# Experts converted early, a row buffer packed by tile, and tile rows loaded by transposing DMAs

## The chip, the cores and the metric

The kernel runs on one core of a Trainium2 chip. The metric is the device time of one execution in microseconds (us), and the median over several runs is what counts. The engines are TensorE (PE in the profile; PEld is its weight load), VectorE (DVE), ScalarE (ACT), GpSimd (POOL) and SyncE (SP), which here issues nearly all DMAs.

## What is computed

Two gated layers on `x` of shape (4, 256, 256), 1024 tokens in all: layer 0 is cross-attention to 64 context tokens and a ternary MLP, layer 1 is an int8-rounded cross-attention and a mixture of experts. Only the last is touched by most of the change. Each token goes to 4 of 16 experts and through a shared MLP:

```python
routing_probs = jax.nn.softmax(x @ gate_w.T, axis=-1)
topk_w, topk_idx = jax.lax.top_k(routing_probs, K)            # K = 4 of E = 16
topk_w = topk_w / topk_w.sum(axis=-1, keepdims=True)
combine = (jax.nn.one_hot(topk_idx, E, dtype=x.dtype) * topk_w[..., None]).sum(1)
shared = _silu_mul(x @ shared_gate_up.T, SI) @ shared_down.T   # SI = 704
shared = shared * jax.nn.sigmoid(x @ shared_gate_vec.T)
def step(acc, ew):                                             # over the 16 experts
    w_gu, w_d, cw = ew
    h = _silu_mul(x @ w_gu.T, I)                               # I = 176
    return (acc + h @ w_d.T * cw[:, None], None)
```

## The kernel before

Tokens are handled in 8 tiles of 128, two tiles for each of 4 batches. Up to the mixture of experts the five engines each walk through the same hand-written list of stages, `ORDER` (a stage name and a batch), and each does its own part of a stage: so the list sets the order on every queue, and semaphores set the times. `we:e` in that list converts expert `e`.

**Expert weights.** float32 products are made from float16 halves: a weight times 256 is rounded to a high part, and what is left is the low part. SP first copies the experts' pieces from one DRAM tensor to another, `wx`, in 86 DMAs, so that each expert is one block of 128 x 1216; then it fills the row buffer with padding rows; then it loads the experts (`load_expert`), the first four after `go_psum`, the next six after the MLP of layer 0, the last six among the shared weights. For experts 0 to 9 ScalarE writes the high part and scales the raw block (`high_expert`, L757 and L760) and POOL subtracts (`low_expert`, L628). For 10 to 15 ScalarE writes the high part and DVE the low one (L1237), both within the loop over the shared MLP.

**Routing.** After the last router product DVE shifts the logits (`route_logits`), ScalarE takes the exponentials (`route_exp`), DVE finds the four experts of each token (`route_top`, mask at L1273) and the combine weights. TensorE counts with triangular and all-one matrices how many tokens stand ahead in each expert (`ranks`, L1624 to L1628, after the second half step of the shared MLP), DVE turns that into row numbers (`route_index`, L1298), and POOL scatters 32 times 128 rows (L663) to the DRAM buffer `xs`. A row is 256 high and 256 low float16 values, the token's number and its 16 combine weights. `xs` holds 1024 rows for each expert, so it has to be filled with padding first (16 x 1152 KB).

**Shared MLP.** 12 half steps (6 chunks of weights by 2 halves of the tokens): TensorE's gate and up products into PSUM banks 0 to 3, ScalarE and DVE between, down products into banks 4 to 7. Then DVE adds the sums to `X` (`base`, L1450), which TensorE waits for.

**Tile loop.** 47 tiles of 128 rows, each of one expert. SP reads a table for the first row of tile `i` and loads it into one of 8 slots (`ld_xs`). In iteration `i` the engines do: TensorE transposes the rows of tile i+2 into PSUM (L1798, four blocks), multiplies gate and up of tile i+1 (L1815 to L1817), transposes the hidden values of tile i-1 (L1827 to L1829) and multiplies down for tile i-2 (L1844 to L1848); ScalarE copies the transposed rows to SBUF (`evac_tokens`, L898), does the silu (L905), scales the output by the combine weights (L920) and rounds the hidden values (L912); DVE takes over the transposed hidden values (L1478), multiplies (L1458), picks the tile's combine weights (L1464, L1465) and subtracts (L1471); POOL adds the output rows to one of three accumulators in DRAM by an indirect DMA (L670), and waits ahead of it for the add three tiles back, as they go to the same accumulator. At the end SP loads the three accumulators, DVE adds them to `X`, and SP stores.

## Time and profile before

| | us |
|---|---|
| median of the 3 runs | 481.09 (479.77 to 481.18) |
| the profiled execution | 481.74 |
| its span on the core | 479.9 |
| TensorE busy | 352.8 |
| VectorE busy | 307.3 |
| ScalarE busy | 244.3 |
| GpSimd busy | 206.5 |

The profile is of one execution. The span is what its trace covers; the execution's own time has 1.8 us around it. The mean granted clock of TensorE was 0.84 of full speed. In rows of the timeline the columns are start, duration, engine, line, operation, tensors and shapes, count, and in brackets the idle time just before it on that engine with what ended it.

### The profile page before, as it was taken

The page shows a single profiled execution, that of the slowest core. Times are in us where ns is not written, and L with a number is a line of the kernel's source. Part 1 is how long each engine was busy: PE and PEld are TensorE (multiplying, and loading weights), DVE is VectorE, ACT ScalarE, POOL GpSimd, SP SyncE. Part 2 cuts the span into 40 slices and gives each one's busy share as a digit, 9 for nine tenths or more (in the row PEclk, how much of TensorE's full clock was granted, in tenths as well). Part 3 has the DMA queues.
Part 4 walks back from the last instruction along what each step waited for, and adds up shares of the span by engine and source line. Part 5 has one row for each costly group of instructions (what it writes and reads, how often), then busy time and mean ns, then how long its engine had stood idle before and what let it go on. Part 6 is the DMA issues. An engine that isn't in the chain of part 4 may idle for free.

```text
span 479.9 us, 8214 instructions
## 1 busy us (share of the span) xinstructions
PE 352.8 (74%) x2268; PEld 242.7 (51%) x2268; DVE 307.3 (64%) x900; ACT 244.3 (51%) x465; POOL 206.5 (43%) x245
## 2 busy tenths in 40 slices
PE   0848997675863446957798868999479999999900
PEld 0536784454742124735567754556356666666500
DVE  2698569497684497987862666886525454555406
ACT  1203343798614985736646552445246666666500
POOL 2732148101053242215444321887507767776730
PEclk9987799976886587859857857999869999999955
DMA  6997676699995101003221420565247878887568
GB/s 204 418 387 196 152 185 157 167 375 372 370 372 185 53 1 53 1 1 105 82 73 53 131 74 12 174 207 213 100 124 124 136 124 138 124 135 102 60 118 276
DMA packets 70523, 75.98 MB, mean 158 GB/s; under 512 B 19792, under 2 KB 65360, under 8 KB 69968
## 3 DMA queue, kind: packets, MB, share of 16 engines
q1 hardware_dynamic: 62176, 64.57, 43.4%
q0 software_dynamic: 8304, 10.88, 14.0%
q8 instruction: 21, 0.34, 0.3%
q14 instruction: 22, 0.18, 0.1%
HBM read 40.42 MB, written 44.45 MB: 177 GB/s over the span
## 4 chain that ended last, share of the span: by engine, by line
SPq 30%; PE 23%; issue 13%; DVE 11%; POOL 10%; ACT 6%; DMA 6%; POOLq 1%; ACTq 0%; DVEq 0%
SPq L447 29%; POOL xs L663 6%; PE ps L1604 3%; DMA early<-wx 2%; POOL acc L670 2%; PE ps L1827 2%; PE ps L1815 2%; DMA acc<-qhl,mid 2%; ACT late L912 1%; PE ps L1817 1%; PE ps L1816 1%; DVE late L1471 1%; PE ps L1844 1%; DMA xhl<-acc 1%; PE ps L1613 1%
## 5 line engine op out<-in xcount | busy, mean ns | idle before, releaser
L670 POOL DMA_INDIRECT acc<-qhl,mid x47 | 72.7, 1547 | 43.5 <-ACT qhl L920 18.9
L663 POOL DMA_INDIRECT xs<-early,mid x32 | 37.8, 1183 | 26.3 <-issue 26.3
L920 ACT ACTIVATE qhl<-ps,wT 128x256 f32<-128x256 f32 x47 | 22.3, 474 | 33.6 <-PE ps L1848 28.8
L1471 DVE TENSOR_TENSOR late<-hT,late 128x176 f16<-128x176 f32 x47 | 16.8, 357 | 31.6 <-ACT late L912 31.6
L898 ACT ACTIVATE late<-ps 128x512 f16<-128x512 f16 x47 | 27.1, 576 | 10.5 <-PE ps L1798 10.5
L1815 PE MATMUL ps<-early,late 128*128 x94 | 30.2, 321 | 0.1
L1816 PE MATMUL ps<-early,late 128*128 x94 | 30.1, 321 | 0.0
L1817 PE MATMUL ps<-early,late 128*128 x94 | 30.1, 320 | 0.0
L1478 DVE COPY late<-ps 128x384 f16<-128x384 f16 x47 | 16.8, 357 | 15.9 <-PE ps L1829 15.9
L1088 DVE TENSOR_REDUCE mx<-ps 128x8 bf16<-128x512 f32 x32 | 20.6, 684 | 8.8 <-PE ps L1564 8.6
L628 POOL TENSOR_TENSOR early<-mid,early 128x1216 f16<-128x1216 f32 x6 | 15.1, 2509 | 24.3 <-ACT mid L760 24.3
L568 POOL TENSOR_SCALAR ve<-mv 128x2 f32<-128x2 f32 x16 | 4.7, 292 | 47.7 <-DVE mv L958 47.5
L628 POOL TENSOR_TENSOR early<-early 128x1216 f16<-128x1216 f32 x4 | 10.0, 2490 | 34.2 <-ACT early L760 34.2
L1798 PE MATMUL ps<-idh,early 128*128 128x128 f16 x188 | 19.0, 225 | 7.5 <-DMA early<-xs 7.5
L1458 DVE SCALAR_TENSOR_TENSOR hT<-ps,hT 128x176 f32<-128x176 f32 x47 | 15.5, 331 | 10.2 <-ACT hT L905 10.2
L1590 PE MATMUL ps<-mT,negs 128*128 128x256 bf16 x64 | 21.2, 331 | 0.0
L876 ACT ACTIVATE qhl<-oo 128x512 f16<-128x512 f32 x12 | 7.6, 630 | 24.7 <-DVE oo L1413 24.7
L1741 PE MATMUL ps<-xhl,PT 128*128 128x512 f16 x48 | 19.2, 400 | 0.7 <-ACT xhl L682 0.7
L1798 PEld LDWEIGHTS ps<-idh,early 128*128 128x128 f16 x188 | 14.8, 100 | 9.3 <-issue 7.2
L1742 PE MATMUL ps<-xhl,PT 128*128 128x512 f16 x48 | 19.0, 396 | 0.0
L912 ACT ACTIVATE late<-hT 128x176 f16<-128x176 f32 x47 | 18.3, 390 | 1.2 <-DVE hT L1458 1.2
L1743 PE MATMUL ps<-xhl,PT 128*128 128x512 f16 x48 | 18.7, 390 | 0.0
(296 smaller groups left out, 1151.2 us busy)
## 6 DMA issues: line engine op xcount, KB each, us to landing
xs<-xhl SPq DMA_DIRECT2D x16, 1152.0 KB, 12.0
mid<-wx SPq DMA_DIRECT2D x12, 608.0 KB, 4.0
early<-xs SPq DMA_DIRECT2D x47, 144.0 KB
acc<-xhl SPq DMA_DIRECT2D x3, 1152.0 KB, 18.5
early<-wx SPq DMA_DIRECT2D x4, 608.0 KB, 6.2
PT<-experts SPq DMA_DIRECT2D x6, 384.0 KB, 4.4
early<-w SPq DMA_DIRECT2D x2, 1024.0 KB, 11.3
wx<-experts SPq DMA_DIRECT2D x8, 256.0 KB, 3.4
```

The costliest lines, as they stand in the source:

```text
L447: sp.dma_start(dst, src).then_inc(s, 16)
L628: gp.tensor_tensor(weights_of(e, 1), raw_of(e), weights_of(e, 0), ALU.subtract).then_inc(we_lo, 1)
L663: gp.indirect_dma_start(xs, bass.IndirectOffsetOnAxis(idx[:, t, k:k + 1], 0), XRi[:, t, :], None, bounds_check=XROWS - 1).then_inc(scat_do ...
L670: gp.indirect_dma_start(acc[i % NACC], bass.IndirectOffsetOnAxis(tok[:, i:i + 1], 0), oev[:, i % 4, :], None, bounds_check=(T + 1) * P - 1 ...
L898: nc.scalar.activation(xT[:, i % 3, :], bank_f16(2 + i % 2)[:, 0:2 * D], ACT.Copy).then_inc(xt_evac, 1)
L912: nc.scalar.activation(h16r[:, i % 3, :, 0], th32[:, i % 3, :], ACT.Copy).then_inc(hh_done, 1)
L920: nc.scalar.activation(oev[:, i % 4, :], ps[:, 6 + i % 2, 0:D], ACT.Copy, scale=cwt[:, i:i + 1]).then_inc(out_evac, 1)
L1471: v.tensor_tensor(h16r[:, i % 3, :, 1], th32[:, i % 3, :], h16r[:, i % 3, :, 0], ALU.subtract).then_inc(hl_done, 1)
L1798: ins = tr(bank_f16(2 + i % 2)[:, j * P:(j + 1) * P], XR[:, i % NXR, j * P:(j + 1) * P], idh[:, :])
L1815: mm(o, x(0, k), w(0, k), start=k == 0, stop=False)
L1816: mm(o, x(1, k), w(0, k), start=False, stop=False)
L1817: ins = mm(o, x(0, k), w(1, k), start=False, stop=k == KC - 1)
```

## The change

- **Experts.** `wx` now holds finished float16 halves. SP loads an expert's raw pieces straight into one of two SBUF blocks (`load_raw`), only the odd 48 rows of the down weights go by way of a small DRAM tensor `wt`; ScalarE (experts 0 to 4 and 9 to 11, stage `ehi`) or POOL itself (the other eight, two more instructions each) scales; POOL subtracts (stage `elo`, now for all 16); SP stores the result to `wx` and later loads all halves into their final place. DVE does none. The stages lie from the first attention on. For the first two chunks of shared weights POOL subtracts in DVE's place.
- **Row buffer.** The padding between experts goes: `xs` has 47 x 128 rows, in tile order, so a tile's first row is known when the program is built. The row number now needs the scan of tile starts, which moves ahead of the scatter; the table of rows goes.
- **Routing.** `route_logits`, `route_exp` and `route_top` are done for 6 tiles early (`rz:0`, `rt:0`) and for 2 at the end; the ranks stand behind the first half step, with the last two tiles' transposes.
- **Tile loop.** SP loads two tiles by one transposing DMA into one of four pair slots, 24 in all; TensorE's transposes and ScalarE's copies go. The token numbers and weights of all tiles come in six DMAs behind the first pair, and DVE works out all combine weights at once after the second tile. In the accumulators a partition's 8 tokens now lie side by side.

The diff, cut to its core:

```diff
-NP = 10
-REG = B * S
-XROWS = E * REG + P
+BY_ACT = (0, 1, 2, 3, 4, 9, 10, 11)
+NXP = NXR // 2
+XROWS = NT * P
...
-            f_tr:2 x1:3 f_up:2 f_rows:3 down:0 we:0 f_act:2 x2:0 f2_tr:1 x_rows:0 f_tr:3 f_up:3 f_stats:2 f_act:3
...
+            ternary q0:1 qb0:1 h_stats:2 max_tr0:0 exp0:0 ehi:0 max0:1 pv0:0 h_stats:3 max_tr0:1 elo:0 o0:0 exp0:1
...
+            f_tr:1 max0:3 f_up:1 f_stats:0 ehi:4 f_act:1 elo:4 f_norm:0 elo:5 pv0:2 f_stats:1 max_tr0:3 f2_rows:0 o0:2 o_tr:2
...
+            lg:2 rz:0 r_rows:3 rt:0 r_tr:3 router:3 xhl:2 lg:3 rz:1 r_lo:3 xhl:3 rt:1"""
...
-            for e in range(E):
-                load(xs[e * REG:(e + 1) * REG, :].rearrange("(t p) n -> p t n", p=P),
-                     pad_row.bitcast(I32).unsqueeze(1).broadcast_to([P, T, ROW // 2]), st_init)
-            load(xs[E * REG:XROWS, :], pad_row.bitcast(I32), st_init)
-
-            def load_expert(e):
-
-                if e >= 2:
-                    sp.wait_ge(*low_of(e - 2))
-                load(raw_of(e), wx[e], ld_we[e % 2])
+                    load(dst[at:at + hi - lo, EB - 2 * D:EB - D], experts[c, lo:hi, KC * 2 * P:WC], ld_we[e % 2])
+                if e == 0:
+                    sp.wait_ge(wt_ready, 16 * (sum(tails) + 1))
+                load(dst[:, EB - D:EB], wt[e], ld_we[e % 2])
+
+            def store_expert(e):
+
+                sp.wait_ge(we_lo, e + 1)
+                load(wx[e], eout[e % 2], st_we[e % 2])
...
-            sp.wait_ge(wx_ready, 16 * wx_loads)
-            sp.wait_ge(go_psum, T)
-            for e in range(4):
-                load_expert(e)
-            sp.wait_ge(squared["rms"], T)
-            sp.wait_ge(f2_psum, T)
-            sp.wait_ge(v_psum, 2 * B)
-            sp.wait_ge(kh_done, 16)
-            sp.wait_ge(kl_done, 16)
-            sp.wait_ge(vblk_done, 6 * B)
...
+            load_raw(0)
+            load_raw(1)
+            for a in range(NACC):
+                load(acc[a].rearrange("(t p) d -> p t d", p=P), zero_row.unsqueeze(1).broadcast_to([P, T + 1, D]), st_init)
+            for e in range(2, E):
+                store_expert(e - 2)
+                load_raw(e)
+                if 2 <= e < 2 + len(xs_parts):
+                    init_rows(*xs_parts[e - 2])
+                if e == 12:
+                    sp.wait_ge(lt_psum, 4 * B)
+                    sp.wait_ge(av_psum, T)
+                    sp.wait_ge(go_psum, T)
+                    load_experts(0, 6)
+            store_expert(E - 2)
+            store_expert(E - 1)
+            sp.wait_ge(st_we[0], 16 * (E // 2))
             load_shared(0)
             load_shared(1)
-            load_expert(10)
-            load_expert(11)
-            load_shared(2)
-            load_expert(12)
-            load_shared(3)
-            load_expert(13)
-            load_shared(4)
-            load_expert(14)
-            load_shared(5)
-            load_expert(15)
+            sp.wait_ge(squared["rms"], T)
+            sp.wait_ge(q2_ready, T)
+            load_experts(6, 9)
+            sp.wait_ge(lt_psum, 8 * B)
+            sp.wait_ge(f1_psum, 2 * T)
+            sp.wait_ge(f2_psum, T)
+            sp.wait_ge(v_ready, 2 * T)
+            sp.wait_ge(affine_f, T)
+            sp.wait_ge(biased_ready["down"], T)
+            load_experts(9, E)
...
-            for i in range(NT):
-                at = sp.value_load(rti[0:1, i:i + 1], min_val=0, max_val=E * REG)
-                if i >= NXR:
-                    sp.wait_ge(xt_psum, i - NXR + 1)
-                    sp.wait_ge(cw_ready, i - NXR + 1)
-                load(XRi[:, i % NXR, :], xs[bass.ds(at, P), :], ld_xs[i % NXR])
+            sp.wait_ge(tr_done["R"], T)
+
+            def transpose_rows(j):
+
+                n = min(2, NT - j)
+                if j >= NXR:
+                    sp.wait_ge(g_psum, NSH + min(j - NXR + 2, NT))
+                sp.dma_start_transpose(xT[:, j // 2 % NXP, :, 0:n * P],
+                                       xs[j * P:(j + n) * P, 0:D].bitcast(F16)).then_inc(row_load(j)[0], 16)
+
+            transpose_rows(0)
+            for first, last in xs_parts:
+                load(meta[:, first:last, :].bitcast(I32),
+                     xs[first * P:last * P, D:D + GV].rearrange("(i p) n -> p i n", p=P), ld_meta)
+            for j in range(2, NT, 2):
+                transpose_rows(j)
...
-                gp.wait_ge(we_hi, high_count(e) + 1)
-                gp.tensor_tensor(weights_of(e, 1), raw_of(e), weights_of(e, 0), ALU.subtract).then_inc(we_lo, 1)
+                hi, lo = out_of(e, 0), out_of(e, 1)
+                if e in BY_ACT:
+                    gp.wait_ge(*scaled_by_act(e))
+                else:
+                    gp.wait_ge(*loaded(e))
+                    if e >= 2:
+                        gp.wait_ge(*stored(e - 2))
+                    link(gp.tensor_scalar(hi, eraw[e % 2], WS, 0.0, ALU.mult, ALU.add))
+                    link(gp.tensor_scalar(eraw[e % 2], eraw[e % 2], WS, 0.0, ALU.mult, ALU.add))
+                gp.tensor_tensor(lo, eraw[e % 2], hi, ALU.subtract).then_inc(we_lo, 1)
...
-            def evac_tokens(i):
-
-                act.wait_ge(xt_psum, i + 1)
-                if i >= 3:
-                    act.wait_ge(g_psum, NSH + i - 2)
-                nc.scalar.activation(xT[:, i % 3, :], bank_f16(2 + i % 2)[:, 0:2 * D], ACT.Copy).then_inc(xt_evac, 1)
 
...
+                dve.wait_ge(count_psum, 1)
+                step(v.tensor_scalar(tcv, ps[:, 6, 0:E], 63.5, 1.0 / P, ALU.add, ALU.mult))
+                step(v.tensor_scalar(tcv, tcv, MAGIC, None, ALU.add))
+                step(v.tensor_scalar(scan[:, 0, E:2 * E], tcv, -MAGIC, None, ALU.add))
+                for j, d in enumerate((1, 2, 4, 8)):
+                    step(v.tensor_tensor(scan[:, (j + 1) % 2, E:2 * E], scan[:, j % 2, E:2 * E],
+                                         scan[:, j % 2, E - d:2 * E - d], ALU.add))
                 dve.wait_ge(rank_psum, 1)
                 rank = ps[:, 7, 0:T * E].rearrange("p (t e) -> p t e", t=T)
-                step(v.tensor_tensor(key[:, :, :], rank, c32[:, C_BASE:C_BASE + E].unsqueeze(1).broadcast_to([P, T, E]), ALU.add))
-                v.tensor_scalar(tcv, ps[:, 7, T * E:(T + 1) * E], 63.5, 1.0 / P, ALU.add, ALU.mult)
-                step(v.tensor_tensor(key[:, :, :], key[:, :, :], msk[:, T:2 * T, :], ALU.mult))
+                step(v.scalar_tensor_tensor(key[:, :, :], scan[:, 0, E - 1:2 * E - 1].unsqueeze(1).broadcast_to([P, T, E]),
+                                            float(P), rank, ALU.mult, ALU.add))
+                step(v.scalar_tensor_tensor(key[:, :, :], key[:, :, :], 1.0, msk[:, T:2 * T, :], ALU.add, ALU.mult))
...
-            def tile_combine(i):
-
-                dve.wait_ge(ld_xs[i % NXR], 16 * (i // NXR + 1))
-                v.tensor_copy(tok[:, i:i + 1], XRi[:, i % NXR, D:D + 1])
-                v.scalar_tensor_tensor(oh[:, i, :], XRf[:, i % NXR, D + 1:D + 1 + E], 1.0, oh[:, i, :], ALU.mult, ALU.mult,
-                                       accum_out=cwt[:, i:i + 1]).then_inc(cw_ready, 1)
+            def combine_weights():
+
+                dve.wait_ge(ld_meta, 16 * len(xs_parts))
+                v.tensor_copy(tok, meta[:, :, 0].bitcast(I32))
+                step(v.tensor_tensor(oh[:, :, :], meta[:, :, 1:GV], oh[:, :, :], ALU.mult))
+                v.tensor_reduce(cwt, oh[:, :, :], axis=AX.X, op=ALU.add).then_inc(cw_ready, 1)
 
...
-                if n == 1:
+                if n == 0:
+                    for t in tiles(B - 1):
+                        row_columns(t)
+                    pe.wait_ge(lg_copied, T)
                     ranks()
+                    pe.wait_ge(tr_evac["R"], T)
...
-            def token_columns(i):
-
-                pe.wait_ge(ld_xs[i % NXR], 16 * (i // NXR + 1))
-                if i >= 2:
-                    pe.wait_ge(xt_evac, i - 1)
-                for j in range(2 * KC):
-                    ins = tr(bank_f16(2 + i % 2)[:, j * P:(j + 1) * P], XR[:, i % NXR, j * P:(j + 1) * P], idh[:, :])
-                ins.then_inc(xt_psum, 1)
-
             def gate_up(i, e):
 
-                pe.wait_ge(xt_evac, i + 1)
+                pe.wait_ge(*row_load(i))
                 if i >= 2:
                     pe.wait_ge(h32_done, NSH + i - 1)
                 o = ps[:, i % 2, 0:2 * EI]
 
                 def x(r, k):
-                    return xT[:, i % 3, (r * KC + k) * P:(r * KC + k + 1) * P]
+                    return xT[:, i // 2 % NXP, r * KC + k, i % 2 * P:(i % 2 + 1) * P]
 
```

How the work now stands on the engines at three places. First ScalarE before the change, at the MLP of layer 0 (`fqT` are the transposed rows of its input, `early` here an expert's block at L757 and L760, the hidden values at L833):

```order
L682 ACTIVATE oT<-ps 128x256 x2
L829 ACTIVATE th<-ps 128x256 x2
L682 ACTIVATE fqT<-ps 128x256 x2
L757 ACTIVATE early<-early 128x1216
L760 ACTIVATE early<-early 128x1216
L833 ACT_TABLE_LOAD
L833 ACTIVATE early<-early 128x1024 x2
L836 ACT_TABLE_LOAD
L836 ACTIVATE early,fsum<-early 128x1024 x2
L859 ACTIVATE mid<-ps 128x1024 x2
```

The same engine now, at the first attention (`PT` are its exponentials, `late` the raw block of an expert):

```order
L766 ACTIVATE mT<-ps 128x256
L774 ACTIVATE PT<-ps,mbias 128x512 x4
L799 ACTIVATE late<-late 128x1216
L801 ACTIVATE late<-late 128x1216
L766 ACTIVATE mT<-ps 128x256
L774 ACTIVATE PT<-ps,mbias 128x512 x4
L733 ACTIVATE oT<-ps 128x256 x2
L799 ACTIVATE xhl<-late 128x1216
L801 ACTIVATE late<-late 128x1216
```

The pair of expert 0 moved from behind the input of batch 2's MLP to behind the first batch's exponentials. Where it stood, ScalarE now goes from the copies of `fqT` straight to the activation tables.

POOL before, in the MLP of layer 0 (factors of its norms):

```order
L583 TENSOR_SCALAR fsum<-fsum 128x2
L585 TENSOR_SCALAR ve<-fvar 128x2
L586 TENSOR_TENSOR rs<-ve,eh 128x2
L592 TENSOR_SCALAR zz<-ssq 128x2
L593 TENSOR_TENSOR zz<-zz,eh 128x2
L583 TENSOR_SCALAR fsum<-fsum 128x2
L585 TENSOR_SCALAR ve<-fvar 128x2
L586 TENSOR_TENSOR rs<-ve,eh 128x2
L592 TENSOR_SCALAR zz<-ssq 128x2
L593 TENSOR_TENSOR zz<-zz,eh 128x2
```

and now, the same norm factors with experts 4, 5 and 6 between them (L670 and L671 scale, L672 subtracts):

```order
L617 TENSOR_SCALAR fsum<-fsum 128x2
L619 TENSOR_SCALAR ve<-fvar 128x2
L620 TENSOR_TENSOR rs<-ve,eh 128x2
L672 TENSOR_TENSOR late<-late 128x1216
L626 TENSOR_SCALAR zz<-ssq 128x2
L627 TENSOR_TENSOR zz<-zz,eh 128x2
L670 TENSOR_SCALAR xhl<-late 128x1216
L671 TENSOR_SCALAR late<-late 128x1216
L672 TENSOR_TENSOR xhl<-late,xhl 128x1216
L617 TENSOR_SCALAR fsum<-fsum 128x2
L619 TENSOR_SCALAR ve<-fvar 128x2
```

Seven instructions on 128 x 1216 values stand between norm factors where there was none.

TensorE in the tile loop before, from the last product of one tile's down step to the gate and up step of another (128x352 is `gate` and `up` side by side):

```order
L1848 ISA
L1848 MATMUL ps<-early,late 128x256
L1798 MATMUL ps<-idh,early 128x128 x4
L1815 ISA
L1815 MATMUL ps<-early,late 128x352
L1816 MATMUL ps<-early,late 128x352
L1817 ISA
L1817 MATMUL ps<-early,late 128x352
```

and now:

```order
L1867 ISA
L1867 MATMUL ps<-early,late 128x256
L1834 ISA
L1834 MATMUL ps<-early 128x352
L1835 MATMUL ps<-early 128x352
L1836 ISA
L1836 MATMUL ps<-early 128x352
```

The four transposes of the rows are gone, and nothing stands in their place on this engine.

## Rows read from the trace of the kernel before

**Rows 1.** The page: busy time of each engine, and the chain's shares by engine

```profile
PE 352.8 (74%) x2268; PEld 242.7 (51%) x2268; DVE 307.3 (64%) x900; ACT 244.3 (51%) x465; POOL 206.5 (43%) x245
...
SPq 30%; PE 23%; issue 13%; DVE 11%; POOL 10%; ACT 6%; DMA 6%; POOLq 1%; ACTq 0%; DVEq 0%
```

**Rows 2.** Timeline of SP's queue, the DMAs that it issues up to 180 us

```profile
32.04 62.06 SPq L447 DMA_DIRECT2D wx<-experts  x86
94.14 47.90 SPq L447 DMA_DIRECT2D xs<-xhl  x17
142.16 38.16 SPq L447 DMA_DIRECT2D early<-wx  x4
```

**Rows 3.** Timeline at the first expert, ScalarE and TensorE

```profile
150.83 1.22 ACT L757 ACTIVATE early<-early 128x1216 f16<-128x1216 f32 x1 [11.87 <-DMA early<-wx]
...
161.16 0.37 PE L1513 MATMUL ps<-idb,nrb 128*128 128x128 bf16 x2 [12.66 <-ACT mid L859]
```

**Rows 4.** Windows: stretch, its us, busy us of each engine, clock, DMA share, GB/s

```profile
0.00:142.00 142.00, 100.11 (x530) 74.32 (x530) 101.19 (x247) 61.64 (x105) 45.80 (x110) 0.87 0.88 278
142.00:287.00 145.00, 98.72 (x584) 71.70 (x584) 102.99 (x255) 88.13 (x135) 50.20 (x57) 0.73 0.22 72
360.00:440.00 80.00, 77.69 (x664) 51.16 (x662) 41.15 (x222) 52.83 (x147) 56.75 (x37) 1.00 0.82 129
```

**Rows 5.** The chain of waits: expert pieces on it (start, us, what)

```profile
150.83 1.23 ACT early L757
...
201.05 2.50 POOL early L628
...
218.44 2.48 POOL early L628
...
252.73 1.22 ACT mid L760
```

**Rows 6.** Timeline of DVE's centring, and of POOL's subtraction beside the second one

```profile
131.92 0.62 DVE L1122 TENSOR_SCALAR cen<-X,mv 128x256 f32<-128x256 f32 x2
...
201.05 2.50 POOL L628 TENSOR_TENSOR early<-early 128x1216 f16<-128x1216 f32 x1 [13.15 <-ACT early L760]
201.36 2.61 DVE L1122 TENSOR_SCALAR cen<-X,mv 128x256 f32<-128x256 f32 x2
```

**Rows 7.** Timeline: POOL's scalings of 512 columns in the first attention

```profile
19.12 5.40 POOL L600 TENSOR_SCALAR early<-mid,c 128x512 f16<-128x512 f32 x8
```

**Rows 8.** Timeline of routing: first rank product, row numbers

```profile
294.24 0.22 PE L1624 MATMUL ps<-mid,tri 128*128 128x128 bf16 x1
...
296.55 0.18 DVE L1298 TENSOR_SCALAR mid<-m 128x32 int32<-128x32 f32 x1
```

**Rows 9.** Scatters (min/median/max ns), a long one, DVE's last sums, tile loads

```profile
L663 POOL DMA_INDIRECT xs<-early,mid x32: 969/981/2216, 297.8 to 344.1; - x32
...
302.66 2.22 POOL L663 DMA_INDIRECT xs<-early,mid  x1 [0.30 <-issue]
...
341.09 3.40 DVE L1450 SCALAR_TENSOR_TENSOR X<-ps,sg,X 128x256 f32<-128x256 f32 x8
...
347.53 5.89 SPq L447 DMA_DIRECT2D early<-xs  x6
```

**Rows 10.** Timeline of TensorE, one tile in mid-loop

```profile
402.59 0.39 PE L1798 MATMUL ps<-idh,early 128*128 128x128 f16 x4
...
402.81 0.31 PE L1815 MATMUL ps<-early,late 128*128 x1
...
404.73 0.39 PE L1798 MATMUL ps<-idh,early 128*128 128x128 f16 x4
```

**Rows 11.** POOL's scatter-adds: the group (ns), then single ones late in the loop

```profile
L670 POOL DMA_INDIRECT acc<-qhl,mid x47: 1535/1547/1579, 360.5 to 459.8; - x47
...
434.64 1.54 POOL L670 DMA_INDIRECT acc<-qhl,mid  x1 [0.68 <-issue]
...
441.05 1.55 POOL L670 DMA_INDIRECT acc<-qhl,mid  x1 [0.59 <-DMA acc<-qhl,mid]
...
457.91 1.55 POOL L670 DMA_INDIRECT acc<-qhl,mid  x1 [0.30 <-DMA acc<-qhl,mid]
459.77 1.54 POOL L670 DMA_INDIRECT acc<-qhl,mid  x1 [0.30 <-issue]
```

**Rows 12.** DMA packets, MB and engine share: 40 to 50 us, then 348 to 453

```profile
q1 hardware_dynamic: 4050, 1.49, 62.5%
...
q0 software_dynamic: 6025, 5.50, 46.9%
q1 hardware_dynamic: 6768, 6.93, 26.5%
```

317 lines of the change are left out of this document (151 added, 166 removed).

## Prediction

> **What bounds the kernel now.** The page first [rows 1]: no engine is busy for much over 70% of the span, and the chain of waits is led by SP's queue, 30%. So the bound changes from stage to stage, and I read SP's timeline, then the chain, then a table of windows, then single tiles.
>
> SP's timeline [rows 2] shows why that queue leads: after the loads it issues 86 copies that lay the experts out anew in DRAM (62 us) and 17 that fill the row buffer `xs` with padding (47.9 us). Only behind them, at 142.16, stands the first expert's load. ScalarE reaches its conversion about 139 and waits 11.87 us for it [rows 3]; TensorE, behind ScalarE's copies, waits 12.66 us. This is the one large stall of the first 287 us. In that part DVE is the busiest but one [rows 4]: 101 of 142 us, then 103 of 145; POOL has 46 and 50, ScalarE 62 and 88. So work moved to POOL or ScalarE before 142 us finds gaps, but these are gaps in a chain that hands over every microsecond or two.
>
> In the shared MLP (287 to 343 us) TensorE is dense, and beside it runs the path that decides when the experts' tiles may start: expert masks, ranks, row numbers, 32 scatters by POOL, first tile load [rows 8, 9].
>
> In the tile loop (350 to 455) TensorE is busy 77.7 of 80 us [rows 4] at the full clock: the four transposes of a tile start at 402.59 and again at 404.73 [rows 10], so 2.14 us a tile; over the loop (360.5 to 459.8) it is 99.3/46 = 2.16. POOL, freed of waits at the end, starts a scatter-add every 1.86 us [rows 11]: the second bound, close behind.
>
> **The change, part by part.** The sum is made against the profiled execution, 481.74 us (span 479.9), 0.65 above the median of the runs shown, 481.09.
>
> 1. *The first expert.* The experts' pieces now go straight into SBUF behind 20 small copies and one fill, before the padding. By the present pace (62 us for 86) 20 take 14.5 us; they start where the first expert copy starts now (32) or, as the 3.5 MB of zeros for the accumulators are no longer ahead, some 7 us earlier; expert 0 lies in SBUF between 45 and 52 us, and ScalarE converts it after the first `exp0`, about then. The wait of 11.87 has nothing left to wait for: -11.9. SP's later waits (on `we_lo`, before each store and load) hold nobody else, since all of SP's loads in that part are for the experts.
>
> 2. *Expert pieces of the present chain.* From the stall to 254 the chain runs through six conversions of ScalarE (1.23, 1.22, 1.11, 1.23, 1.11, 1.22) and two subtractions of POOL, 12.1 us in all; the first, the last and POOL's two stand in [rows 5]. Of the ten pairs in that stretch ScalarE keeps two (experts 10, 11), and 9 moves just ahead of it. ScalarE's part, 7.1, times 8/10: -5.7. POOL's part I leave, since POOL now does more.
>
> 3. *What POOL and ScalarE do more.* POOL: 16 subtractions for 10, each 2.5 us; 16 scalings of 128x1216, at 0.675 us for 512 columns [rows 7] 1.6 us each; two subtractions of 768 columns, 1.6. That is 15 + 25.6 + 3.2 = 44 us more, ahead of norm factors in the same queue. It also touches DVE: while a subtraction ran from 201.05 to 203.55, DVE's centring of two tiles took 2.61 us, against 0.62 elsewhere [rows 6]. Four of the ten subtractions held DVE so, by 2 us each. The same share for 6 more subtractions is 4.8 us, for 16 scalings (1.1 each) 7, for the two small ones 1: 12.8 us of DVE. Its lowest price is nothing (DVE has 41 us of gaps before 142), the highest all of it on the chain; I take half, 6.4, as DVE is busy 70% but in lumps. ScalarE's 6 pairs before 142 (14.6 us) sit in 80 us of gaps: 0 to 14.6, I take 3. Sum +9.4, ends 0 and +27.
>
> 4. *Routing and scatter.* The mask is worked out for six tiles early, for two at the end; ranks stand behind the first half step instead of the second. Now the ranks start at 294.24 and the numbers are ready at 296.7 [rows 8]. One half step of dense products is 2.6 us, and about 2 us of DVE's max work leave the path, while eight transposes (1 us) and the scan of tile starts (1.4) enter it: -2.5. The scatters take 1183 ns on the mean against a median of 981 [rows 9], the long ones (2.22 at 302.66) beside DVE's expert subtractions, all gone: -2. The first load of a tile can't pass below 344.5, where DVE ends its sums that begin at 341.09; at 347.53 less 4.5 it would stand at 343, so this cover is just enough. -4.5, ends 0 and -5.
>
> 5. *Tile loop.* The transposes leave TensorE: from 402.59 to the next product at 402.81 is 0.22 us, so its floor is 1.94 a tile; POOL's is 1.86. Between 1.94 and today's 2.16 lies the scatter-add's own landing: with three accumulators POOL waits for the add three tiles back, and at 441.05 it did so [rows 11]: the add three back began at 434.64, so landing takes up to 6.1 us in the loaded loop, which asks for (6.1 + 0.3)/3 = 2.13; in the unloaded end 5.3 was enough, 1.87. I take 2.03: 46 x 0.13 = -5.9, ends -10 and 0. ScalarE's and DVE's savings hide behind TensorE. Against it: the weights and row numbers of all 47 tiles now come in six loads with runs of 68 bytes, 6016 runs, 376 for each of the 16 DMA engines; packets mostly under 512 bytes took 0.625 x 160 us / 4050 = 25 ns [rows 12], so 9.4 us, and pair 1 queues behind them. DVE waits at tile 2 for them, then 2 us of table work; the first scatter-add leaves at 15.5 us after the first tile load, now 13: +2.5, ends 0 and +8. Sum -3.4.
>
> The last stage stays as it is. Together -11.9 - 5.7 + 9.4 - 4.5 - 3.4 = -16.1: **465.6 us**.
>
> **The rivals.**
>
> *A, the transposing loads set the pace (slower).* No row shows one. A pair of tiles is 256 rows of 1 KB; if it goes as 256-byte pieces, it is 64 per engine. At 25 ns [rows 12] that is 1.6 us a pair. The scatter-adds cost 0.469 x 105 us x 16 / 6025 = 131 ns a packet [rows 12], 8 per engine and tile, 2.1 us a pair: 3.7 us for two tiles, 1.85 each, hidden. At the 66 ns of today's row packets (0.265 x 105 x 16 / 6768) it is 4.2 + 2.1 = 6.3, 3.16 a tile: 46 us more loop, 481.7 + 46 + 2.5 - 12.7 = 517 (12.7 is the gain of parts 1 to 4). At 45 ns it is 2.5 a tile, 487. It decides from about 42 ns a piece (2.38 a tile). For it: the DMA engines are busy 82% of the loop already. Against: the bytes fall from 144 to 128 KB a tile. I lean to 25 ns, since these are short packets as there, and keep 66 as the other end. The Trainium skill (VectorE: DVE Perf Modes, The three transpose paths) puts a 128x128 block at 390 ns on TensorE and 1309 ns on the DMA crossbar. If the four blocks of a tile went one after another, that would be 5.2 us a tile and 613 us in all. By the Trainium skill's DMA: Bandwidth & Descriptors (Latency and other measured facts), which has 261 GB/s for a non-contiguous transposing DMA, a pair of 256 KB would take 1.0 us and the sum would stand. *A2, few DMA engines share a transposing load:* say four of the 16 carry the 1024 pieces of a pair; at 25 ns that is 6.4 us beside 2.1, 4.25 a tile, 568 us. That is the first page's rule as a mechanism of this kernel.
>
> *B, the front gives everything back.* POOL's 12.8 us in DVE and ScalarE's 14.6 all on the chain: +27.4 for +9.4, 483.6. For it: DVE is busy 70%, and POOL's triples of 5.7 us stand ahead of norm factors. Against: the long gaps of POOL (13 us at 201.05).
>
> *C, the front gives nothing back and the loop reaches TensorE's floor:* part 3 at +2, part 5 at -10: 481.7 - 11.9 - 5.7 + 2 - 4.5 - 10 = 451.6. For it: the landing time should fall with fewer bytes; against, the 68-byte runs.
>
> *D, no gain in the loop, else as forecast:* POOL waits for its adds as before, 2.16 a tile: 471.5. It lies within my own range.
>
> **How the numbers follow.** Forecast with D 0.54 (454 to 477), C 0.17, A 0.13, A2 0.02, B 0.14. A change under 0.3% (1.4 us) can't be told from none here. B's case spreads over 477 to 490, so some of it is same or faster. Faster 0.73, same 0.05, slower 0.22. The range reaches down to C's 450 and up to 492, past B and the near part of A; left out are the rest of A and A2 (about 0.1) and some of C.
>
> **What would show it.** Right: ScalarE has no wait over 5 us at its first expert, and the shared MLP starts at 277 to 284 us instead of 287.5; the scatter starts about 8 us behind that (10.3 now); a tile takes 1.95 to 2.1 us, POOL waiting for its own adds more often than for ScalarE; DVE waits 5 to 8 us for the weights' loads at the third tile. Wrong: TensorE waits for transposing loads in mid-loop (A); the shared MLP starts at 287 or later (B); or the tile stays at 2.16 (D). The forecast also fails if a transposing load lands over 12 us after its issue, since the four pair buffers let SP run six tiles ahead and no more.

## The result and the profile after

The changed kernel took 486.98 us (median of 4 runs, 486.21 to 488.65) where the kernel before took 480.56 (479.77 to 481.18) on the same chip: ratio 1.0139, 95% interval 1.0104 to 1.0174. A second comparison, on another chip, gave 1.0063 (1.0024 to 1.0102; 10 runs, median 485.15). So the change is slower, by 0.6 to 1.4%, where the forecast had it 3% faster. Beside [rows 1] the page now has:

```profile
PE 340.9 (70%) x2075; PEld 229.7 (47%) x2080; DVE 315.0 (65%) x754; ACT 218.3 (45%) x412; POOL 239.8 (49%) x269
...
PE 34%; DVE 19%; issue 16%; POOL 10%; ACT 8%; DMA 8%; SPq 3%; POOLq 0%; ACTq 0%; DVEq 0%
```

SP's queue left the chain (3% for 30%), and DVE took part of its place (19% for 11%). DVE is busier by 7.7 us over the whole span, although it has no expert to convert any more.

Where the 6.9 us of span come from can be read from a few instructions that both kernels have. The table gives the us at which each stands, and in the last column the us since the row above (the first tile load is counted from the end of the last scatter):

| | before | after | from the row above: before, after |
|---|---|---|---|
| shared MLP starts | 287.5 | 297.9 | 287.5, 297.9 |
| first scatter | 297.8 | 310.3 | 10.3, 12.4 |
| last scatter ends | 345.1 | 352.9 | 47.3, 42.6 |
| base sums end | 344.5 | 356.7 | (beside the scatters) |
| first tile load | 347.5 | 354.4 | 2.4, 1.5 |
| first scatter-add | 360.5 | 371.0 | 13.0, 16.6 |
| accumulators' load | 463.5 | 468.6 | 103.0, 97.6 |
| end | 479.9 | 486.8 | 16.4, 18.2 |

So the front is 10.4 us longer, from the MLP's start to the first tile load it is 3.5 shorter, the loop (first tile load to accumulators' load) 1.7 shorter, the last stage 1.8 longer: 10.4 - 3.5 - 1.7 + 1.8 = 7.0, the 6.9 up to rounding.

**The front.** Windows up to the first product of the shared MLP (columns as in [rows 4]), of the changed kernel:

```profile
0.00:297.90 297.90, 196.25 (x1103) 146.37 (x1108) 227.94 (x521) 146.07 (x237) 133.91 (x190) 0.78 0.53 177
```

and of the kernel before:

```profile
0.00:287.50 287.50, 198.83 (x1114) 146.02 (x1114) 204.18 (x501) 150.27 (x241) 96.00 (x166) 0.80 0.54 174
```

POOL has 37.9 us more, where 44 were forecast (a scaling takes 1.21 us and not 1.6), and DVE 23.8 more. About 3 of DVE's are routing that now lies ahead of this point: *a1_packed_only* below, which has the early routing and not the early conversion, shows 207 us. Which instructions grew shows in DVE's groups by form (busy, mean ns of one, idle before). After:

```profile
L1201 DVE SCALAR_TENSOR_TENSOR early<-early,fsum 128x1024 f32<-128x1024 f32 x8 | 14.2, 1821 | 0.0
L1191 DVE SCALAR_TENSOR_TENSOR early<-ps,dq,early 128x512 f32<-128x512 f32 x16 | 11.4, 745 | 1.3 <-PE ps L1634 1.0
L1209 DVE TENSOR_REDUCE am<-early 128x1 f32<-128x1024 f32 x8 | 9.3, 1207 | 0.0
L1256 DVE TENSOR_SCALAR qf<-cen,sK 128x256 f32<-128x256 f32 x8 | 5.3, 698 | 0.1
L1220 DVE TENSOR_TENSOR sK<-sR,zz 128x2 f32<-128x2 f32 x4 | 5.1, 1286 | 0.1
```

The same five before:

```profile
L1153 DVE SCALAR_TENSOR_TENSOR early<-ps,dq,early 128x512 f32<-128x512 f32 x16 | 11.4, 746 | 5.7 <-PE ps L1613 5.4
L1163 DVE SCALAR_TENSOR_TENSOR early<-early,fsum 128x1024 f32<-128x1024 f32 x8 | 10.4, 1336 | 0.0
L1171 DVE TENSOR_REDUCE am<-early 128x1 f32<-128x1024 f32 x8 | 9.3, 1207 | 0.0
...
L1218 DVE TENSOR_SCALAR qf<-cen,sK 128x256 f32<-128x256 f32 x8 | 2.5, 350 | 0.1
...
L1182 DVE TENSOR_TENSOR sK<-sR,zz 128x2 f32<-128x2 f32 x4 | 1.1, 280 | 0.1
```

An instruction that reads two SBUF operands went from 1336 to 1821 ns, a scaling from 350 to 698, one on two columns from 280 to 1286. These are means over a few long ones and many unchanged ones. The reduction (1207) and the form whose first operand lies in PSUM (746, 745) kept their time, but they say little: none of the eight reductions and one of those sixteen ran beside a conversion. What ran beside one shows more. Here POOL's subtraction covers a reduction from SBUF and then a scaling of two columns:

```profile
244.18 0.73 DVE L1398 TENSOR_REDUCE am<-oo 128x1 f32<-128x256 f32 x2
244.34 2.49 POOL L672 TENSOR_TENSOR late<-late 128x1216 f16<-128x1216 f32 x1
244.94 1.90 DVE L1247 TENSOR_SCALAR sA<-am 128x2 f32<-128x2 f32 x1
```

The two reductions take 0.73 us together, as they do where POOL is short (b1); the scaling starts 0.6 us into POOL's instruction and ends with it, at 246.84 for 246.83. A product of two operands of two columns does the same, and ScalarE waits for what it writes:

```profile
191.58 2.48 POOL L672 TENSOR_TENSOR late<-late 128x1216 f16<-128x1216 f32 x1
191.63 2.45 DVE L1220 TENSOR_TENSOR sK<-sR,zz 128x2 f32<-128x2 f32 x1
194.12 1.24 ACT L902 ACTIVATE early<-early,magic,sK 128x1024 f32<-128x1024 f32 x1 [3.57 <-DVE sK L1220]
```

So this is no general slowness of DVE: certain forms stand still until POOL's instruction is over. The Trainium skill (SBUF — State Buffer, 🔬 SBUF: two separate sides) says that DVE and GpSimd share a pair of ports as an exclusive lock, which a DVE instruction wants if it has two inputs in SBUF or runs in a 2-port mode. The rows agree: the two-operand product and the scaling were held, the reductions were not.

A second cost is in POOL's own queue. The timeline of POOL around 110 us, where expert 5's three instructions stand:

```profile
110.72 1.21 POOL L670 TENSOR_SCALAR xhl<-late 128x1216 f16<-128x1216 f32 x1
112.00 1.21 POOL L671 TENSOR_SCALAR late<-late 128x1216 f32<-128x1216 f32 x1
113.30 2.48 POOL L672 TENSOR_TENSOR xhl<-late,xhl 128x1216 f16<-128x1216 f32 x1
115.75 0.19 POOL L617 TENSOR_SCALAR fsum<-fsum 128x2 f32<-128x2 f32 x1
```

and ScalarE, whose next instruction reads that `fsum`:

```profile
115.97 1.15 ACT L784 ACTIVATE mid<-early,fsum 128x1024 bf16<-128x1024 f32 x1 [6.29 <-POOL fsum L617]
```

5 us of conversion stand ahead of a factor that takes 0.19. The same happens at the end of the front, the stretch up to the shared MLP: POOL waits 14.5 us for ScalarE's copy of the second chunk of shared weights, and the sum of `X` and bias that DVE needs stands behind it.

```profile
283.34 1.64 POOL L677 TENSOR_TENSOR late<-late 128x768 f16<-128x768 f32 x1 [14.49 <-ACT late L808]
284.94 1.41 POOL L659 TENSOR_TENSOR xbp<-X,rbb 128x256 f32<-128x256 f32 x2
...
285.76 1.10 DVE L1235 SCALAR_TENSOR_TENSOR X<-ps,dq,xbp 128x256 f32<-128x256 f32 x2 [3.29 <-issue]
```

**The loop.** Start of the tile loop, SP, then TensorE, DVE and POOL:

```profile
354.40 1.87 SPq L561 DMA_TRANSPOSE early<-xs  x1
356.31 4.48 SPq L453 DMA_DIRECT2D PT<-xs  x6
360.84 9.38 SPq L561 DMA_TRANSPOSE early<-xs  x5
...
357.82 0.32 PE L1834 MATMUL ps<-early 128*128 x1 [2.80 <-DMA early<-xs]
364.94 0.47 PE L1834 MATMUL ps<-early 128*128 x1 [3.99 <-DMA early<-xs]
...
363.40 0.20 DVE L1484 COPY mid<-PT 128x47 int32<-128x47 int32 x1 [0.90 <-DMA PT<-xs]
...
371.03 1.57 POOL L721 DMA_INDIRECT acc<-qhl,mid  x1 [18.12 <-ACT qhl L960]
```

The six loads of weights cost SP 4.5 us to issue, and the second pair stands behind them in its queue; TensorE waits 4.0 us for it. After that the transposing loads never hold anybody: of 24, TensorE waited for two, both here. All of them (duration of the issue, then issue to landing):

```profile
L561 SPq DMA_TRANSPOSE early<-xs x24: 1190/1234/2052, 354.4 to 442.3; - x24
...
  PE ps L1834: 6.8, 2
...
DMA to landing us min/median/max: 3.3/4.0/5.8
```

A pair lands 4 us after its issue; one is needed every 4.07 us, and there are four slots. The scatter-adds give the pitch (the time from one tile to the next), (464.74 - 371.03)/46 = 2.037 us:

```profile
461.02 1.56 POOL L721 DMA_INDIRECT acc<-qhl,mid  x1 [0.30 <-DMA acc<-qhl,mid]
462.89 1.54 POOL L721 DMA_INDIRECT acc<-qhl,mid  x1 [0.30 <-issue]
464.74 1.55 POOL L721 DMA_INDIRECT acc<-qhl,mid  x1 [0.30 <-issue]
```

### The profile page after: what moved, and what is told of

It reads as the page before. It is cut to its first block, busy times and chain, and to the rows that moved or that the text cites. A ratio compares the mean times of both kernels' runs of the same rounds, so it can differ in the third digit from the quotient of the medians.

```text
span 486.8 us, 7301 instructions
## 1 busy us (share of the span) xinstructions
PE 340.9 (70%) x2075; PEld 229.7 (47%) x2080; DVE 315.0 (65%) x754; ACT 218.3 (45%) x412; POOL 239.8 (49%) x269
## 3 DMA queue, kind: packets, MB, share of 16 engines
q0 software_dynamic: 8304, 10.88, 12.8%
## 4 chain that ended last, share of the span: by engine, by line
PE 34%; DVE 19%; issue 16%; POOL 10%; ACT 8%; DMA 8%; SPq 3%; POOLq 0%; ACTq 0%; DVEq 0%
POOL xs L714 5%; DMA acc<-qhl,mid 4%; SPq L453 3%; PE ps L1834 3%; PE ps L1634 3%; PE ps L1625 2%; PE ps L1569 2%; PE ps L1836 2%; PE ps L1835 2%; DVE mx L1126 2%; PE ps L1717 2%; PE ps L1719 2%; PE ps L1846 1%; DMA xhl<-acc 1%; PE ps L1608 1%
## 5 line engine op out<-in xcount | busy, mean ns | idle before, releaser
L714 POOL DMA_INDIRECT xs<-early,mid x32 | 33.2, 1037 | 26.2 <-issue 26.2
L1491 DVE TENSOR_TENSOR late<-hT,late 128x176 f16<-128x176 f32 x47 | 16.8, 358 | 38.1 <-ACT late L952 38.1
L1834 PE MATMUL ps<-early 128*128 x94 | 30.8, 327 | 6.9 <-DMA early<-xs 6.8
L1836 PE MATMUL ps<-early 128*128 x94 | 30.6, 325 | 0.0
L1835 PE MATMUL ps<-early 128*128 x94 | 30.5, 324 | 0.0
L1498 DVE COPY late<-ps 128x384 f16<-128x384 f16 x47 | 16.8, 357 | 13.3 <-PE ps L1848 13.0
L1608 PE MATMUL ps<-qhl,early 128*128 128x256 f16 x64 | 20.6, 322 | 5.3 <-ACT mT L766 3.0
L945 ACT ACTIVATE hT<-ps 128x176 f32<-128x176 f32 x47 | 14.9, 318 | 20.7 <-PE ps L1836 20.0
L672 POOL TENSOR_TENSOR xhl<-late,xhl 128x1216 f16<-128x1216 f32 x8 | 19.9, 2489 | 4.7 <-ACT late L801 4.4
L1585 PE MATMUL ps<-early,qhl 128*128 128x512 f16 x32 | 13.3, 438 | 12.6 <-DVE mx L1126 12.6
L672 POOL TENSOR_TENSOR late<-late 128x1216 f16<-128x1216 f32 x8 | 20.4, 2552 | 1.7 <-ACT late L801 1.4
L1609 PE MATMUL ps<-qhl,early 128*128 128x256 f16 x64 | 20.4, 319 | 0.0
L1610 PE MATMUL ps<-qhl,early 128*128 128x256 f16 x64 | 20.3, 318 | 0.0
L1766 PE MATMUL ps<-xhl,late 128*128 128x512 f16 x48 | 19.4, 405 | 0.4 <-ACT xhl L733 0.4
L733 ACT ACTIVATE hT<-ps 128x256 f32<-128x256 f32 x24 | 8.3, 381 | 24.9 <-PE ps L1534 24.8
L1441 DVE SCALAR_TENSOR_TENSOR oo<-ps,oo 128x512 f32<-128x512 f32 x12 | 8.3, 690 | 17.2 <-PE ps L1768 13.4
L1767 PE MATMUL ps<-xhl,late 128*128 128x512 f16 x48 | 19.2, 400 | 0.0
```

The costliest lines, as they stand in the source:

```text
L672: gp.tensor_tensor(lo, eraw[e % 2], hi, ALU.subtract).then_inc(we_lo, 1)
L714: gp.indirect_dma_start(xs, bass.IndirectOffsetOnAxis(idx[:, t, k:k + 1], 0), XRi[:, t, :], None, bounds_check=XROWS - 1).then_inc(scat_do ...
L1608: mm(o, high, qh[:, b % 2, c, :], start=True, stop=False)
L1609: mm(o, high, ql[:, b % 2, c, :], start=False, stop=False)
L1610: mm(o, low, qh[:, b % 2, c, :], start=False, stop=False)
L1834: mm(o, x(0, k), w(0, k), start=k == 0, stop=False)
```

## The experiments

Each ratio is to the kernel before on the same chip. "Front" is the start of the shared MLP in the profiled run, with busy us up to there. *b1_short_pool* and *b5_short_scalings* leave values uncomputed (their blocks are zeroed once at the start instead); all others compute everything.

| kernel | ratio (interval) | front | DVE, ScalarE, POOL busy |
|---|---|---|---|
| before | 1 | 287.5 | 204, 150, 96 |
| changed | 1.0139 (1.0104 to 1.0174) | 297.9 | 228, 146, 134 |
| d1_changed_again | 1.0063 (1.0024 to 1.0102) | 295.0 | 228, 146, 134 |
| b1_short_pool | 0.9509 (0.9479 to 0.9538) | 269.9 | 197, 145, 81 |
| b5_short_scalings | 0.9979 (0.9958 to 1.0001) | 286.8 | 222, 146, 117 |
| b2_act_scales | 0.9903 (0.9863 to 0.9943) | 286.3 | 215, 164, 114 |
| b3_slo_behind | 1.0023 (0.9997 to 1.0048) | 290.9 | 229, 146, 134 |
| b4_elo_moved | 0.9954 (0.9909 to 0.9999) | 289.6 | 230, 146, 137 |
| b6_mended | 0.9867 (0.9841 to 0.9893) | 287.5 | 218, 164, 114 |
| b7_dve_for_pool | 0.9654 (0.9585 to 0.9724) | 275.7 | 216, 145, 79 |
| a1_packed_only | 0.9813 (0.9777 to 0.9849) | 278.2 | 207, 148, 95 |
| a2_loop_of_before | 0.9763 (0.9722 to 0.9805) | 274.8 | 206, 149, 95 |
| c1_two_pairs_first | 0.9759 (0.9705 to 0.9812) | 274.0 | 207, 149, 96 |
| c2_rows_apart | 0.9739 (0.9711 to 0.9767) | 274.6 | 206, 149, 96 |
| c4_plain_loop | 0.9795 (0.9766 to 0.9824) | 275.6 | 206, 149, 95 |
| c5_dve_two_copies | 0.9729 (0.9681 to 0.9777) | 274.0 | 210, 148, 73 |
| c3_lows_on_dve | 0.9597 (0.9561 to 0.9634) | 272.0 | 210, 136, 74 |

**Theory 1:** POOL's conversions cost the front, by holding DVE and by standing in its queue. **Theory 2:** the new places of ScalarE's copies and their loads do. **Theory 3:** the packed buffer, the routing or the loop do.

*a1_packed_only* undoes the experts' part alone (86 copies to `wx`, stages `we`, experts 10 to 15 in the shared MLP), and keeps the rest.

> The row buffer, the routing and the tile loop of the change, with the experts' conversion of the kernel before. If the change lost its time through the early conversion (more work and other places of it on POOL and ScalarE), the stall of 11.9 us still goes, since only 6 fills instead of 17 stand ahead of the first expert's load, and the shared MLP starts near 276 us. With +2 for the routing, -1.7 for the loop and +1.8 for the last stage that is 470 to 475 us, and TensorE waits under 2 us at its first product behind ScalarE's first expert. If the packed buffer, the routing in two groups or the transposing loads cost the time, it stays at 480 us or above.

474.11 us; the shared MLP starts at 278.2. ScalarE waits 2.4 us for the first expert instead of 11.9, since the fills of `xs` take 13 us of SP's queue instead of 47.9; TensorE then waits 3.2 us, where under 2 was expected, instead of 12.7. Theory 3 is out: without the early conversion the change gains 1.9%.

*a2_loop_of_before* also undoes the loop: `load(XRi[:, i % NXR, :], xs[i * P:(i + 1) * P, :], ...)`, transposes and copies as before.

> As a1_packed_only, but the tile loop of the kernel before: one plain load per tile, TensorE's four transposes and ScalarE's copy, weights picked tile by tile. If the transposing loads pay as the trace of the change reads (a pitch of 2.04 for 2.16 us, less 3.6 us of later start), this is 1 to 4 us slower than a1_packed_only, 472 to 477. If they pay nothing or cost time, it is as fast or faster than a1_packed_only, and the pitch is 2.16 or less.

471.44, below a1 and not above, against the expectation. But up to the shared MLP the two are the same program, and there a2 was 3.3 us ahead. From first tile load to accumulators' load a2 takes 115.9 us and a1 114.2, with pitches of 2.156 and 2.026. The traces read as expected; the difference of the two medians is the other way round. *c4_plain_loop* below repeats the comparison.

*b1_short_pool*

```diff
-                    link(gp.tensor_scalar(hi, eraw[e % 2], WS, 0.0, ALU.mult, ALU.add))
+                    link(gp.tensor_scalar(hi[:, 0:2], eraw[e % 2][:, 0:2], WS, 0.0, ALU.mult, ALU.add))
...
-                gp.tensor_tensor(lo, eraw[e % 2], hi, ALU.subtract).then_inc(we_lo, 1)
+                gp.tensor_tensor(lo[:, 0:2], eraw[e % 2][:, 0:2], hi[:, 0:2], ALU.subtract).then_inc(we_lo, 1)
```

> The changed kernel with POOL's instructions on the experts cut to 2 columns, everything in its place, so the low halves (and the high halves of eight experts) are not computed. If POOL's expert work costs the time (DVE held by it, norm factors behind it), DVE's busy time up to the shared MLP falls from 238 to about 214 us, and the time from 487 to 463 to 471 us. If ScalarE's expert copies, the loads behind which they wait, or the new order cost it, the time stays at 480 us or above.

459.86, better than the range. Its window up to the shared MLP:

```profile
0.00:269.90 269.90, 195.87 (x1107) 145.45 (x1108) 196.75 (x522) 145.12 (x237) 80.53 (x190) 0.80 0.58 196
```

53.4 us of POOL's work made DVE busy for 31.2 more and the front 25 to 28 us longer. DVE's forms are back at 1343 ns (two SBUF operands), 402 (scaling) and 161 (two columns). Theory 1 holds, theory 2 is out: with ScalarE's copies in their places and all loads, the shared MLP starts at 269.9. The clock is not the cause either: it is 0.80 here and 0.78 in the changed kernel, but TensorE's products up to the shared MLP take 195.9 us here and 196.3 there. What b1 can't tell is what POOL's *added* work costs, since it also takes away the ten subtractions that the kernel before has.

*b5_short_scalings* cuts only POOL's 16 scalings to two columns; *b2_act_scales* gives them to ScalarE (`BY_ACT = tuple(range(16))` and eight more `ehi` stages).

> The changed kernel with POOL's 16 scalings cut to 2 columns and its 16 subtractions whole, so eight experts are not scaled. The 16 scalings are 19.4 of the 53.4 us that b1_short_pool took from POOL. If what counts is POOL's time, whatever the instruction, a third of b1_short_pool's gain comes: ratio 0.99 to 0.995. If only the subtractions hold DVE (two reads, a 16-bit result), it stays above 1.005; if the scalings hold it most, it is under 0.98.

> The changed kernel with all 16 experts scaled by ScalarE, each just ahead of POOL's subtraction, so POOL has 16 scalings of 1.2 us less and ScalarE 16 copies of 1.2 us more. If POOL's time is what counts (it holds DVE for 58% of it: 31.2 of 53.4 us, from the changed kernel against b1_short_pool), DVE's busy time before the shared MLP falls by about 11 us and the ratio to the kernel before from 1.014 to 0.99 to 1.00. If it is the conversions as such that cost, on whichever engine, ScalarE's 19.6 us stand in the chain instead and the ratio stays at 1.01 or more.

b5 gained less than expected, and lies between the cases named: DVE fell by 6.3 us for 16.9 of POOL's, 37% and not 58. b2 came as expected, with DVE 13.3 us less. The ratios leave their order open, since all of b5's runs had a granted clock of 0.82 and b2's 0.822 to 0.844. Both say that POOL's time counts, and that 19 us of ScalarE's cost less than the same on POOL.

*b3_slo_behind* moves POOL's subtractions for the shared weights (stages `slo:0` and `slo:1`) behind `wp:2`; *b4_elo_moved* moves `elo:5` behind `f_stats:1`, `elo:9` behind `f_stats:3` and `elo:12` behind `down:3` as well.

> The changed kernel with POOL's two subtractions for the shared weights moved in its queue behind the last but one wp stage. If the second of them, which waits 14.5 us for ScalarE, holds up the sum of X and bias that DVE waits for, DVE's wait of 3.3 us at 285.8 goes, and the time falls by 2 to 4 us, to 483 to 485. If TensorE then waits for something else as long, it stays at 487.

> b3_slo_behind, and in POOL's queue experts 5, 9 and 12 moved behind the next norm factor or bias sum, with no work taken away. If the place in POOL's own queue costs (ScalarE waited 6.3 us at 116 us for a norm factor behind expert 5), this is 4 to 8 us below b3_slo_behind: ratio 0.985 to 0.995. If DVE held by POOL is the cost, wherever POOL's work lies, the ratio stays within 0.005 of b3_slo_behind's 1.002, and DVE's busy time before the shared MLP stays near 229 us.

b3: 1.0023, against 1.0139 and 1.0063 for the changed kernel: a gain of 0.4 to 1.2%, 2 to 5.5 us, of which the wait explains 3.3. DVE's busy time is the same 229. b4: 0.7% below b3, and the two intervals just meet; if real it is 3 us for three moved stages with no work removed. ScalarE's wait of 6.3 us for `fsum`, which b3 still has, is 1.25 here, and yet the shared MLP starts only 1.3 us earlier than in b3:

```profile
108.91 1.15 ACT L784 ACTIVATE mid<-early,fsum 128x1024 bf16<-128x1024 f32 x1 [1.25 <-POOL fsum L617]
```

So most of that long wait was not worth its length: other waits took its place.

*c1_two_pairs_first*, from a1:

```diff
             transpose_rows(0)
+            transpose_rows(2)
             for first, last in xs_parts:
```

> a1_packed_only with the second pair of tile rows loaded ahead of the six loads of weights and token numbers. If the late start of the loop is SP's own issue time (4.5 us for the six, then 1.9 for the second pair, and TensorE waits 4.0 us for that), the first scatter-add stands 13 to 14.5 us behind the first tile load instead of 17.1, and the time is 2.5 to 4 us below a1_packed_only's, ratio 0.973 to 0.976. If the first add waits for the weights' own landing, it comes as late as there and nothing changes (0.981).

The first scatter-add stands 14.7 us behind the first tile load instead of 17.1, but the pitch is 2.062 for 2.026; from first tile load to accumulators' load it is 0.9 us shorter. The ratio of 0.976 lies in the range expected, but for another reason: the front, the same code as in a1, was 4.2 us ahead. DVE now waits for the weights themselves:

```profile
336.61 2.68 SPq L540 DMA_TRANSPOSE early<-xs  x2
339.33 4.93 SPq L451 DMA_DIRECT2D PT<-xs  x6
...
346.86 0.20 DVE L1463 COPY mid<-PT 128x47 int32<-128x47 int32 x1 [1.44 <-DMA PT<-xs]
```

*c2_rows_apart*, from c1: `c32[:, C_TOK + t] = P * t + r` again, and the accumulators loaded as `(t p) d -> p t d`. *c4_plain_loop* is a2_loop_of_before with the same edit.

> c1_two_pairs_first with the accumulators' rows laid out as in the kernel before (token 128 t + p, so a partition's loads are single rows of 1 KB and not pairs side by side). If that layout is why the last stage takes 17.7 to 18.2 us from the accumulators' load in every kernel that has the change's, and 16.4 in the one without, it is 16.0 to 16.8 here, and the time is 1.5 us below c1_two_pairs_first's: ratio 0.971 to 0.975. If the last stage stays at 17.7 or more, the layout is not it.

> a2_loop_of_before (packed rows, plain loads, TensorE's transposes) with the accumulators' rows as in the kernel before: the same as c2_rows_apart but for the tile loop. If the transposing loads pay what the traces read, from first tile load to the accumulators' load 115.9 us here and 113.3 there, this one is 2 to 3 us slower than c2_rows_apart. If the difference lies within 1 us or is the other way round, the transposing loads bring nothing that a measurement of the whole can tell.

The last stage of c2 takes 466.3 - 449.9 = 16.4 us, as expected. DVE begins the second batch of tokens 7.4 us after the first load's issue here, and 9.6 us after it in the changed kernel; c2:

```profile
449.90 0.88 SPq L451 DMA_DIRECT2D PT<-acc  x2
454.76 0.69 DVE L1494 TENSOR_TENSOR oo<-X,PT 128x512 f32<-128x512 f32 x1 [13.95 <-DMA xhl<-acc]
457.32 0.69 DVE L1494 TENSOR_TENSOR oo<-X,PT 128x512 f32<-128x512 f32 x1 [0.53 <-DMA xhl<-acc]
```

the changed kernel:

```profile
468.59 0.83 SPq L453 DMA_DIRECT2D PT<-acc  x2
474.27 0.69 DVE L1515 TENSOR_TENSOR oo<-X,PT 128x512 f32<-128x512 f32 x1 [14.81 <-DMA xhl<-acc]
478.17 0.69 DVE L1515 TENSOR_TENSOR oo<-X,PT 128x512 f32<-128x512 f32 x1 [1.88 <-DMA xhl<-acc]
```

c4 is 3.5 us slower than c2 (473.00 and 469.48, 6 runs each; the intervals just touch, at 0.9766 and 0.9767). c4's last stage takes 17.6 us, though it has the layout of before. Over all runs the stage takes 16.4 to 17.6 us in the seven kernels with rows apart (before, c2, c3, c4, c5, b6, b7; mean 16.8) and 17.2 to 18.2 in the ten with rows side by side (mean 17.8): the layout is worth about 1 us, less than c1 against c2 alone reads. The traces read 116.0 us from first tile load to accumulators' load for c4 and 112.6 for c2: the transposing loads pay about 3 us.

*c3_lows_on_dve* and *c5_dve_two_copies*, from c2, for experts 0 to 9:

```diff
-                gp.tensor_tensor(weights_of(e, 1), raw_of(e), weights_of(e, 0), ALU.subtract).then_inc(we_lo, 1)
...
-                if e < NP:
-                    act.wait_ge(we_hi, high_count(e))
-                    nc.scalar.activation(raw_of(e), raw_of(e), ACT.Copy, scale=WS).then_inc(we_hi, 1)
...
+                elif stage == "we":
+                    if b:
+                        low_expert(b - 1)
```

c5 keeps ScalarE's second copies and lets DVE subtract from them.

> c2_rows_apart with the subtraction of experts 0 to 9 on DVE in one instruction (1.43 us, as for experts 10 to 15) in place of ScalarE's second copy (1.2 us) and POOL's subtraction (2.5 us). If POOL's subtraction costs the kernel the DVE time that it holds, about 1 us of 2.5 (DVE 207.1 us busy before the shared MLP against 196.7 without POOL's expert work), DVE's busy time there rises by only 4 to 6 us for 14.3 us of added work, ScalarE's falls by 12, and the time stays within 2 us of c2_rows_apart. If POOL's subtraction there is nearly free, DVE's rises by 12 to 14 and the time by 5 us or more.

> c3_lows_on_dve with ScalarE's second copies left in (10 of 1.2 us) and DVE subtracting from them. c3_lows_on_dve was 4.8 us below c2_rows_apart (0.960 for 0.974). If that came from ScalarE's second copies, which stood in the chain, this one is back at 0.970 or more. If it came from POOL no longer holding DVE, it stays at 0.958 to 0.965.

c3: 464.70 us, 4.8 below c2, more than either case expected; DVE rose by 3.6 us for 14.2 of added work. c5: 469.61, back at c2. So POOL's subtraction against DVE's is an even trade here, and the gain goes with ScalarE's second copies, 12 us of work: c3's ratio is 1.3 points below c5's, with intervals apart. Not all of it is traced to them: of 3.8 us between the two profiled spans the front shows 2.0 (272.0 and 274.0), and the rest lies in stretches where both run the same code.

*b6_mended* collects b2, b3, c1, c2 and `elo:5` behind `f_stats:1`; *b7_dve_for_pool* gives DVE the 16 subtractions, without second copies.

> The changed kernel with the edits of b2_act_scales, b3_slo_behind, c1_two_pairs_first and c2_rows_apart, and expert 5's subtraction behind the next norm factor: the early conversion at its best. The single gains are 2.4%, 1.2%, 0.5% and 0.3%; if they add up the ratio is 0.970 to 0.975, as fast as c2_rows_apart, which converts late. If the first two are one and the same DVE time, it is 0.980 to 0.985, and converting early loses to converting late.

> b6_mended with the 16 subtractions on DVE in one instruction (1.43 us, 22.9 us in all) in place of POOL's (39.8 us) and ScalarE's second copies (19.4 us), each some stages behind ScalarE's first copy. If POOL is what made the early conversion dear, DVE's busy time before the shared MLP stays at 214 to 220 us, the shared MLP starts at 276 to 281 us instead of 287.5, and the ratio is 0.965 to 0.975. If it is the early place of the conversions, among stages where DVE is dense, DVE's own 22.9 us cost as much as POOL's held ones, and the ratio stays at 0.985 or more.

b6: 0.9867, worse than both cases: the single gains don't add up. b7 also has each subtraction one or a few stages later. It came to 0.9654, at the edge of its expected range, 2.1% below b6 for 34.5 us less of POOL and 19.4 less of ScalarE. DVE does 22.9 us more work and is yet busy 2 us less (216 for 218). Against b1, where nobody subtracts, DVE is 19.0 us busier and the front only 5.8 longer. So the early place as such is not what costs.

*d1_changed_again*

> The changed kernel as it is, beside the others on this chip. Its loss holds on another chip if the ratio is 1.009 to 1.018, the clock granted near 0.826 and the shared MLP starts at 295 to 300 us; if part of the loss was that profile's low clock (0.67 from 165 to 222 us, 0.77 before), a run with a clock of 0.835 or more comes out 3 us or more below one at 0.825.

The ratio is below the range expected, 1.0063; the front started at 295.0. The granted clock from 165 to 222 us was 0.67 in the first profile and is 0.76 here, where 0.5 is the lower of its two levels (1.2 GHz) and 1 the upper (2.4 GHz). The first profile:

```profile
165.00:222.00 57.00, 30.09 (x157) 20.60 (x159) 52.46 (x93) 34.84 (x51) 26.70 (x31) 0.67 0.55 173
```

and *d1_changed_again*:

```profile
165.00:222.00 57.00, 27.19 (x157) 18.65 (x155) 52.43 (x92) 35.28 (x51) 25.83 (x30) 0.76 0.54 170
```

The products recorded in this stretch (157 and 155) take 2.9 us less in d1. Its runs at a mean clock of 0.840 to 0.843 took 483.1 to 485.3 us, those at 0.833 to 0.837 took 487.3 to 487.7. So up to 3 us of the first loss may be clock. That the ratio is above 1 is not: even the quick runs lie above 482.35, the median of the kernel before on that chip.

## Why the prediction was wrong

The sum was 465.6 us, and 486.98 were measured. The front was to end 8.2 us earlier (parts 1 to 3: -11.9 - 5.7 + 9.4) and ended 10.4 later, or 7.5 in d1. The step that failed is part 3, what POOL and ScalarE do more.

Part 1, *the first expert*: the stall went as forecast; ScalarE's longest wait for an expert's load is now 1.5 us. The five kernels that convert late but are without most of the stall (a1, a2, c1, c2, c4) start the shared MLP at 274.0 to 278.2, 9 to 14 us ahead of 287.5, for the 11.9 of the sum.

Part 2, *expert pieces of the present chain*, was not measured alone. With POOL's expert work cut (b1) the front ends at 269.9, 17.6 ahead of 287.5, and parts 1 and 2 add up to -17.6. That agreement is in part luck: b1 also lacks the ten subtractions, 25 us of POOL, that the kernel before does in its front.

Part 3, *what POOL and ScalarE do more*, had +9.4, with an upper end of 27. Together with part 2 that is +3.7 for the early conversion against the late one. The changed kernel's fronts (297.9 and 295.0) against those five show 17 to 24. By b1, POOL's expert work as a whole is worth 25 to 28. Two factors were too small.

The first is the share of POOL's time in which DVE is held. The prediction took it from the kernel before: 12.8 us of DVE for 44 of POOL, 29%. Against a1, DVE is busy 20.8 us more for 38.9 of POOL's, 53%; against b1, 31.2 for 53.4, 58%. A share read in one place was taken for a property of the instruction. In the new places DVE has more of the forms that can be held beside POOL's work; why it has more there no run separates.

The second is how much of the held time reaches the chain. I took half, as DVE "is busy 70% but in lumps". The front grew by 25 to 28 us where DVE was held 31.2. Even less the 5 to 8 us that moves in POOL's own queue brought (b4), that is more than half. The triples ahead of norm factors, named under rival B, were not priced in the sum either; ScalarE waited 6.3 us behind one of them and DVE 3.3 us at 285.8. The upper end should have carried a larger chance: this is rival B, given 0.14 and priced 483.6, and its sign, a shared MLP that starts at 287 or later, is what the trace shows.

Part 4, *routing and scatter*: forecast -4.5, measured -3.5 from the MLP's start to the first tile load. Its terms 2.6 + 2 - 1 - 1.4 make 2.2 and not 2.5. The scatter started 12.4 us behind the MLP's start, not 8, so the row numbers came later and not earlier; that the scan shares DVE with the first half steps is my reading, and no kernel tested it. The scatters then took 4.7 us less, not 2. The two misses nearly cancel. The floor that part 4 set for the first tile load, the end of DVE's sums, is none: the load stands at 354.4 and the sums end at 356.7.

Part 5, *tile loop*: forecast -3.4, measured -1.7. The pitch was right (2.03 forecast, 2.037). The later start was under-sized, 3.6 us for 2.5, and for another reason: not short packets on the DMA engines but SP's issue time and the order in its queue, as c1 shows, where the second pair goes first and the first scatter-add comes 2.4 us sooner behind the first load than in a1.

*The last stage* was held to stay; it took 1.8 us more. About 1 us of it is the new layout of the accumulators; the rest lies within what this stage differs by between kernels of one layout.

Rivals A and A2 are out: TensorE waits for no transposing load in mid-loop. So are C (the pitch stayed 0.1 above TensorE's floor, and the front gave back a lot) and D (it fell from 2.16). The Trainium skill (VectorE: DVE Perf Modes, The three transpose paths) has 1309 ns for a 128x128 block by DMA. Eight in a row at that price would be 10.5 us a pair, by estimate; here a pair landed after 4.0, so the eight don't go one after another at that price.

With the measured stages the sum is 481.7 + 10.4 - 3.5 - 1.7 + 1.8 = 488.7; the profiled execution took 488.65. The time lies in the stated range, which reached to 492 for B and A, but not on the side that was called likely.

What is left open is how POOL's 25 to 28 us split between the held DVE and POOL's own queue. The five stages that b4 moves in POOL's queue, with no work taken away and DVE as busy as before, brought 5 to 8 us of front (289.6 against 295.0 and 297.9). That points to a share of the queue of this size or more, but fronts of one and the same code lay up to 4.2 us apart (a1, c1). b7 shows that the same subtractions in DVE's own queue cost 5.8 us of front. But no kernel kept POOL's time and took only the hold away.

## What to carry to other kernels

Work moved to an idle engine is free only if nothing it shares is busy: look at which forms of its neighbour's instructions grow while it runs, and take the share from the place where the work will lie, not from where it lay. A queue that also computes small factors for others is not idle, however low its busy share. The packed buffer, the loop and the removed stall were worth 2.6% once the early conversion was left out and the order of loads and the accumulators' layout were mended (c2). One instruction on DVE in place of a copy on ScalarE and a subtraction on POOL made it 4.0% (c3, 464.70 us against 482.48).

## What the hardware showed unexpectedly

- A DVE product of two operands of 128x2 values took 1286 ns on the mean of four with POOL's conversions in the kernel, up to 2.45 us for one, and 161 ns without them (b1).
- A transposing load of two tiles (256 rows of 1 KB) costs SP's queue 1.23 us to issue, a plain tile load 0.98 ([rows 9]: six in 5.89 us), and lands after 4.0 us on the median in the loaded loop.
- Loading the accumulators with a partition's rows side by side is slower than with rows 128 apart: 256 KB take 5.8 us (changed kernel) against 4.8 (c2) from issue to landing, and the last stage about 1 us more on the mean of all kernels.
- Two kernels with the same code up to 270 us differed there by 3.3 us in their profiled runs; a difference under 1% between medians of 4 runs was not to be trusted here.
